# Two attentions and two feed-forwards on eight cores: the first attention split into its two query tiles, with the steps between the attentions laid into their loops

## The chip, the cores and the metric

The kernel runs on all 8 cores of one Trainium2 chip, in one launch, with no traffic between the cores. The metric is the device time in microseconds of the slowest core. A core has TensorE (PE, matmuls and transposes), VectorE (DVE), ScalarE (ACT), GpSimd (POOL) and SyncE (SP, which only issues DMAs here). Each works through its own queue in order; semaphores tie them together.

## What is computed

The input is x of (2, 1024, 128), float32. Four residual layers follow, each on a layer norm of x:

```python
x = x + attn_a(layernorm(x))   # 16 differential heads, causal over 1024 tokens
x = x + ffn(layernorm(x))      # x @ W.T plus one routed low-rank expert of four
x = x + attn_b(layernorm(x))   # per token: a 64 x 64 softmax over channels, 16 heads
x = x + ffn(layernorm(x))      # the same weights again

# attn_a, with 32 half heads of width 4 and values of width 8
att = softmax(where(causal, q @ k.T, -inf)); att = att[:, :, 0] - lam * att[:, :, 1]
out = att @ v; out = out * rsqrt(mean(out * out) + eps) * gamma; return 0.8 * out @ w_proj
# attn_b, for each token and head
w = softmax(where(j <= i, Q[i] * K[j], -inf)); attn[i] = sum_j w[i, j] * V[j]; return attn @ Wo + bo
# ffn
logits = l2norm(x @ Wp.T + bp) @ l2norm(sim) * scale; lw = softmax(logits)
return x @ W.T + lw[top1] * (x @ Wd[top1].T) @ Wu[top1].T
```

## The kernel before

Each core owns 256 of the 1024 queries of one batch (OWN): every fourth token, in two tiles of 128 partitions (TILES, x_all). Keys and values of all 1024 tokens are computed on each core. The program is a row of blocks, and at the end of a block all engines meet.

`phase_a1` (from L148) normalises all tokens, projects them, splits queries and keys into three bf16 parts, and SP and ACT spread these over partitions with many small DMAs. Groups of four half heads are spread in CHUNKS: groups 0 and 1 there, groups 2 and 3, and then 4 to 7, on SP's queue in `phase_a2`, before the large weights (L416).

`phase_a2` (from L295) is the loop of the first attention, eight groups. A group's operand rk is made by four pads (L535 on ACT, L580 on DVE): a copy of the spread keys times a row mask of one half head. Its maxima come in six units of 1024 columns, two for tile 0 (two half heads each, 512 keys) and four for tile 1 (1024 keys): matmuls L441, L446 and L459 into two banks, and a reduction on DVE (L572). GpSimd splits the negated maxima into three bf16 parts (L379, L382), PE turns them into rows (L468), DVE copies these into the queries' operand (L587), and only then may the group's scores start. Scores go through twelve steps of both tiles together (L490, L493, in three slots ST_SLOTS), ACT takes the exponential (L556), PE sums the values (L502) and ACT copies the result out (L530). Units for the next group and the one after are issued between the steps, by a table of steps (ITEM_STEPS). GpSimd also scales wqkv (L395) once the large weights are there.

`phase_a3` (from L642) divides, subtracts the second half head, normalises each head, projects and adds, for both tiles at once. `phase_f` (from L729) is a feed-forward for both tiles: statistics, transpose, routing (L838, L839), straight part (L843), choice, up part (L850), add (L805). It is called as f1 and f2. `stay_awake` (L131) issues idle matmuls into a spare bank while PE has nothing else.

`phase_b` (from L861) is the second attention. Its start computes queries, keys and values of tile 0 (L1131, L1132), running maxima and minima of the keys (scans, L981 and L983) and a bound m (L1000 to L1003). Then a loop of two tiles times 24 chunks: DVE multiplies queries with keys, four chunks ahead (L974), GpSimd subtracts m (L1067), ACT takes the exponential (L1103), DVE multiplies with the values (L1027), and PE adds both up by transposes (L1168). Chunks hold 256 to 2048 columns. The projections of tile 1 lie in tile 0's chunks, the output of tile 0 (L1009, L1182, L1014) in tile 1's.

What sets the order everywhere is the order in which the instructions of each engine are written.

## Time and profile before

| | us |
|---|---|
| median of 3 runs | 334.48 (333.67 to 334.49) |
| the profiled execution | 336.99 |
| its span on the slowest core (first to last instruction) | 335.1 |
| spans of all eight cores | 331.4 to 335.1 |
| PE, DVE, ACT, POOL busy | 275.8, 263.9, 155.9, 171.8 |

The span is what the rows below divide into stages. "Busy" is the sum over the whole span, and the stages have different limits, so each is read by itself. The granted clock is the share of TensorE's full clock. An engine's idle time is put down to what ended it.

### The profile page before, as it was taken

Reading aid. Unit: us, or ns where it says so; the run is one execution under the profiler, and the core shown is the slowest. Engines: PE = TensorE matmul, PEld = TensorE weight load, DVE = VectorE, ACT = ScalarE, POOL = GpSimd, SP = SyncE. Lnnn points to the kernel's source line nnn. Section 1 sums busy time; section 2 is a strip of 40 time slices with the busy share of each in tenths; the row PEclk is TensorE's granted clock in tenths of the full one; section 3 lists DMA queues with packets and bytes.
Section 4 is the critical chain, followed back from the end, with each engine's and each line's share of the span. In section 5 each row is a group of like instructions: output and inputs, shape, how many; then the busy total and the mean of one; then the engine's idle time right before and its main releaser. Section 6 shows DMA issues by size and latency. Waiting matters only on the chain. (4 is left out here: it accounts for less than half of the span.)

```text
span 335.1 us, 6348 instructions; the slowest of 8 cores (331.4 to 335.1 us)
## 1 busy us (share of the span) xinstructions
PE 275.8 (82%) x2653; PEld 202.8 (61%) x2667; DVE 263.9 (79%) x302; ACT 155.9 (47%) x236; POOL 171.8 (51%) x103
## 2 busy tenths in 40 slices
PE   0536799999998879890987998999697987999976
PEld 0322455555654535320977878778587986998953
DVE  1449899889872053289999999999999999999632
ACT  1256267778856502134344444467236444336312
POOL 2000111331011000007999999995999999999300
PEclk9987799999999995596799999999999999999995
DMA  6822781000000000000000000000000000000000
GB/s 180 159 64 71 109 258 68 2 2 5 2 5 3 2 0 0 1 0 0 2 0 0 2 0 2 2 0 3 0 0 2 0 2 0 2 0 2 0 3 16
DMA packets 4188, 8.10 MB, mean 24 GB/s; under 512 B 1248, under 2 KB 2336, under 8 KB 3904
## 3 DMA queue, kind: packets, MB, share of 16 engines
q1 hardware_dynamic: 3584, 6.91, 9.0%
q10 hardware_dynamic: 576, 0.79, 0.9%
q8 instruction: 21, 0.34, 0.4%
q14 instruction: 7, 0.06, 0.1%
HBM read 5.57 MB, written 0.13 MB: 17 GB/s over the span
## 5 line engine op out<-in xcount | busy, mean ns | idle before, releaser
L1067 POOL TENSOR_TENSOR b_p_ring<-b_p_ring,b_m 128x2048 f32<-128x2048 f32 (+7 forms) x48 | 156.2, 3289 | 53.1 <-DVE b_p_ring L974 53.1
L1103 ACT ACTIVATE b_p_ring<-b_p_ring 128x2048 f32<-128x2048 f32 (+7 forms) x48 | 66.8, 1415 | 84.7 <-POOL b_p_ring L1067 84.7
L1168 PE MATMUL b_ps<-k_first,b_p_ring 128*128 128x128 f32 (+3 forms) x576 | 72.8, 278 | 13.2 <-ACT b_p_ring L1103 13.2
L1027 DVE TENSOR_TENSOR b_ev_ring<-b_p_ring,b_ps 128x2048 f32<-128x2048 f32 (+7 forms) x48 | 79.0, 1653 | 1.1 <-ACT b_p_ring L1103 1.1
L974 DVE TENSOR_TENSOR b_p_ring<-b_ps,b_key 128x2048 f32<-128x2048 f32 (+7 forms) x48 | 79.2, 1658 | 0.0
L1168 PE MATMUL b_ps<-k_first,b_ev_ring 128*128 128x128 f32 (+3 forms) x576 | 71.5, 274 | 8.8 <-DVE b_ev_ring L1027 8.8
L1168 PEld LDWEIGHTS b_ps<-k_first,b_p_ring 128*128 128x128 f32 (+3 forms) x576 | 64.0, 137 | 16.4 <-ACT b_p_ring L1103 14.9
L1168 PEld LDWEIGHTS b_ps<-k_first,b_ev_ring 128*128 128x128 f32 (+3 forms) x576 | 62.1, 135 | 13.3 <-DVE b_ev_ring L1027 11.7
L572 DVE TENSOR_REDUCE a_negm<-a_ps 128x1 f32<-128x1024 f32 (+1 forms) x48 | 57.8, 1220 | 7.5 <-PE a_ps L459 5.6
L556 ACT ACTIVATE a_ex<-a_ps 128x512 f32<-128x512 f32 (+4 forms) x96 | 44.1, 490 | 28.2 <-PE a_ps L493 27.8
L379 POOL CAST a_mrows<-a_negm 128x8 bf16<-128x8 f32 x24 | 4.7, 197 | 64.5 <-DVE a_negm L572 58.2
L441 PE MATMUL a_ps<-rk,rq 128*128 128x384 bf16 (+1 forms) x82 | 23.5, 356 | 11.1 <-DVE rk L580 6.5
L502 PE MATMUL a_ps<-a_ex,v 128*32 128x32 f32 (+7 forms) x512 | 27.7, 291 | 1.9 <-ACT o_all L530 1.5
L490 PE MATMUL a_ps<-rq,rk 128*128 128x256 bf16 (+7 forms) x256 | 28.9, 230 | 0.0
L490 PEld LDWEIGHTS a_ps<-rq,rk 128*128 128x128 bf16 x256 | 13.9, 98 | 14.8 <-ACT a_ex L556 7.3
L493 PE MATMUL a_ps<-k_halves 128*128 128x64 bf16 (+1 forms) x96 | 19.3, 203 | 0.0
L1131 PE MATMUL b_ps<-k_wqkv,b_xt 128*128 128x512 f32 x32 | 18.1, 648 | 0.8 <-ACT b_xt L1117 0.4
L535 ACT ACTIVATE rk<-rk_all,k_small 96x1024 bf16<-96x1024 bf16 x15 | 16.8, 1137 | 2.4 <-DMA rk_all<-rows_k 2.1
L502 PEld LDWEIGHTS a_ps<-a_ex,v 128*32 128x32 f32 x512 | 10.9, 109 | 5.0 <-ACT a_ex L556 1.8
L441 PEld LDWEIGHTS a_ps<-rk,rq 128*128 128x128 bf16 x96 | 6.4, 99 | 11.8 <-issue 8.3
L459 PE MATMUL a_ps<-rk,rq 96*32 96x128 bf16 x256 | 12.7, 234 | 0.0
L270 PE MATMUL a_ps_t<-k_first,a_xn 128*128 128x128 f32 x8 | 2.2, 454 | 12.5 <-DVE a_xn L117 12.5
(174 smaller groups left out, 219.5 us busy)
## 6 DMA issues: line engine op xcount, KB each, us to landing
k_wqkv<-in_wqkv SPq DMA_DIRECT2D x1, 2048.0 KB, 10.5
rk<-in_rk_rows SPq DMA_DIRECT2D x4, 256.0 KB, 11.0
rk_all<-rows_k SPq DMA_DIRECT2D x12, 64.0 KB, 2.3
rk_all<-rows_k SPq DMA_DIRECT2D x6, 128.0 KB, 4.8
a_x_keys<-in_x_keys SPq DMA_DIRECT2D x2, 256.0 KB, 6.8
k_wo<-in_wo SPq DMA_DIRECT2D x1, 512.0 KB, 10.3
k_small<-in_small ACTq DMA_DIRECT2D x1, 419.5 KB, 7.7
k_halves<-in_halves SPq DMA_DIRECT2D x1, 352.0 KB, 11.3
```

Of the source, the lines that this page charges most:

```text
L441: nc.tensor.matmul(dst[:, 512 * at + c:512 * at + hi], rq[:, n, t * P:(t + 1) * P], rk[:, n % RK_SLOTS, hh, c:hi], start=True, stop=False, ...
L490: nc.tensor.matmul(dst[:, i * w:(i + 1) * w], rk[:, n % RK_SLOTS, hh, kb * P:(kb + 1) * P], rq[:, n, lo:OWN], start=i == 0, stop=False, sk ...
L493: nc.tensor.matmul(diagonal, k["ident_b"][:], k["mask_k"][:, 0:len(heads), :], start=False, stop=True, skip_group_check=True).then_inc(st_ ...
L502: last = nc.tensor.matmul(ps[32 * hh:32 * hh + 32, O_BANK, lo:OWN], v1[:, kb, 2 * n + hh // 2:2 * n + hh // 2 + 2, :].rearrange("p n c -> ...
L556: nc.scalar.activation(ex[:, (NB * n + kb) % EX_SLOTS, heads[0]:heads[-1] + 1, 0:w], src, ACT.Exp).then_inc(exp_done.sem, 1)
L572: nc.vector.tensor_reduce(negm[:, n % 2, t, heads[0]:heads[-1] + 1], src, X, ALU.max, negate=True).then_inc(item_taken.sem, 1)
L974: nc.vector.tensor_tensor(chunk(p_ring, c), over_rows(ps[:, Q_BANK], c), over_queries(key[:, buf, j0:j0 + ROWS, :], c), ALU.mult).then_inc ...
L1027: nc.vector.tensor_tensor(chunk(ev_ring, c), chunk(p_ring, c), over_queries(values(c), c), ALU.mult).then_inc(ev_done.sem, 1)
L1067: nc.gpsimd.tensor_tensor(pc, pc, over_rows(m[:, half].rearrange("p i h -> p (i h)"), c), ALU.subtract).then_inc(shifted.sem, 1)
L1103: nc.scalar.activation(pc, pc, ACT.Exp).then_inc(exp_done.sem, 1)
L1131: nc.tensor.matmul(ps[:, bank], xt[:, buf], k["wqkv"][:, i, cols], start=True, stop=False)
L1168: last = nc.tensor.matmul(ps[0:width, bank, b // IB * P:(b // IB + 1) * P], rows[:, r, b:hi].rearrange("p i h -> p (i h)"), k["ident"][:], ...
```

## The change

The first attention's loop runs over 16 runs instead of 8 groups: the eight groups of tile 0 first (four key blocks each), then those of tile 1 (eight blocks). A run's scores step holds four half heads and at most 128 queries, in two slots; exponentials have six. rk is kept for all eight groups, so its constant rows are loaded eight times, four of them later, on SP between two chunks of spreads. Pads are of 512 columns: tile 0's by ACT and DVE, tile 1's second half by ACT and GpSimd.

All steps of `phase_a3`, `phase_f` and the start of `phase_b` become methods for one tile (`Small`, `Second`). Tile 0's go through a function `side`, called at each step: now(s) is step s of tile 1's 64. The rest of the first attention, the first feed-forward and the start of the second attention are thus laid into tile 1's runs. Tile 1's go into the start and the first chunks of the second attention's loop, and the last feed-forward of tile 0 into the chunks 8 to 20 of tile 1. After the loop only tile 1's last feed-forward is left. `stay_awake` is called nowhere any more; the small statistics steps give way to bn_aggr; the bias of the routing is added on DVE; of the five blocks after `phase_a1`, each closed by a meeting of all engines, two remain.

The core of the diff:

```diff
-            for slot in range(RK_SLOTS):
-                sp.dma_start(rk[M_ROW:, slot], a["rk_rows"]).then_inc(loaded_rows, 16)
+            for n in range(FIRST_ROWS_LOADED):
+                sp.dma_start(rk[M_ROW:, n], a["rk_rows"]).then_inc(loaded_rows, 16)
...
+class Small:
+
+
+    def __init__(self, nc, ctx, x_all, o_all, k):
...
+    def vector_pairs(self, dve, t):
+        nc = self.nc
+        dve.wait_ge(self.heads_read.sem, self.heads_read.at(t, 2))
+        pairs = self.oh[:].rearrange("p (n s) c -> p n s c", s=2)
+        self.vector.mark(nc.vector.scalar_tensor_tensor(self.o[:], pairs[:, :, 1, :], self.k["minus_lam"][:], pairs[:, :, 0, :], ALU.mult, ALU.add))
+        self.vector.wait(dve)
+        self.vector.mark(nc.vector.tensor_tensor(self.o_squares[:], self.o[:], self.o[:], ALU.mult))
+        self.vector.wait(dve)
+        self.vector.mark(nc.vector.tensor_reduce(self.ms[:, 0, :], self.o_squares[:], X, ALU.add))
+        self.vector.wait(dve)
+        nc.vector.tensor_scalar(self.ms[:, 1, :], self.ms[:, 0, :], 1.0 / A_V, EPS, ALU.mult, ALU.add).then_inc(self.ms_ready.sem, 1)
...
+    def vector_stats(self, dve, q, t):
+        nc = self.nc
+        self.vector.wait(dve)
+        self.vector.mark(nc.vector.bn_stats(self.bn[:], self.x[:, t, :]))
+        self.vector.wait(dve)
+        nc.vector.bn_aggr(self.mv[:], self.bn[:]).then_inc(self.stats_ready.sem, 1)
...
+    def scalar_root(self, act, q):
+        act.wait_ge(self.stats_ready.sem, self.stats_ready.at(q, 1))
+        self.nc.scalar.activation(self.root[:, 0:1], self.mv[:, 1:2], ACT.Ln, bias=self.k["eps"][:]).then_inc(self.root_ready.sem, 1)
+        act.wait_ge(self.root_ready.sem, self.root_ready.at(q, 1))
+        self.nc.scalar.activation(self.root[:, 1:2], self.root[:, 0:1], ACT.Exp, scale=-0.5).then_inc(self.root_ready.sem, 1)
...
+    def pe_xnT(self, pe, q, bank):
+        pe.wait_ge(self.xn_ready.sem, self.xn_ready.at(q, 1))
+        self.nc.tensor.transpose(bank[:, 0:P], self.xn[:], self.k["ident"][:]).then_inc(self.xnT_psum.sem, 1)
...
+    def pe_route(self, pe, q, bank):
+        pe.wait_ge(self.xnT_ready.sem, self.xnT_ready.at(q, 1))
+        self.nc.tensor.matmul(bank[:, 0:ROUTE], self.xnT[:], self.k["wroute"][:], start=True, stop=True).then_inc(self.r_psum.sem, 1)
...
+    def vector_logits(self, dve, q, bank):
+        nc, i, r = self.nc, ROUTE_OF_NORM[q], self.r
+        dve.wait_ge(self.r_psum.sem, self.r_psum.at(i, 1))
+        nc.vector.tensor_tensor(self.pr[:], bank[:, DOWN:ROUTE], self.k["brow"][:, DOWN:ROUTE], ALU.add).then_inc(self.pr_ready.sem, 1)
...
+        EX_SLOTS = 6
+        ex = sb("ex", [P, EX_SLOTS, 4, P])
...
+        SMALL_BANK, ST_BANK, ST_SLOTS, O_BANK, ITEM_BANK = 0, 1, 2, 3, 4
+        bank = ps[:, SMALL_BANK]
+
+        RUNS = TILES * GROUPS
+        UNITS = (((0, 1), (2, 3)), ((0,), (1,), (2,), (3,)))
+        tile_of = lambda g: g // GROUPS
+        group_of = lambda g: g % GROUPS
+        blocks_of = lambda g: FT * (tile_of(g) + 1)
...
+        def items_at(g, at):
+
+            here = []
+            if g == -1:
+                return [("max", 0, 0), ("max", 0, 1), ("max", 1, 0), ("rows", 0, 0), ("max", 1, 1)]
+            if g + 1 < RUNS and at == (4 if blocks_of(g) == NB else 3):
+                here.append(("rows", g + 1, 0))
+            if g + 2 < RUNS:
+                units = len(UNITS[tile_of(g + 2)])
+                every = blocks_of(g) // units
+                if at % every == every - 1:
+                    here.append(("max", g + 2, at // every))
+            return here
...
+            for g in range(RUNS):
+                split(g)
+                if g == 2:
                     pool.wait_ge(const_step.sem, 11)
                     nc.gpsimd.tensor_scalar(k["w_proj"][:], k["w_proj"][:], k["gamma8"][:], None, ALU.mult).then_inc(ready.sem, 1)
-                if n == 3:
+                if g == 4:
...
                     pool.wait_ge(large_loaded.sem, 16 * len(LARGE))
                     nc.gpsimd.tensor_scalar(k["wqkv"][:, 0, :], k["wqkv"][:, 0, :], 0.125, None, ALU.mult).then_inc(scaled.sem, 1)
                     nc.gpsimd.tensor_scalar(k["bias"][0:HID // 32, :], k["bias"][0:HID // 32, :], 0.125, None, ALU.mult).then_inc(scaled.sem, 1)
                     pool.wait_ge(scaled.sem, 2)
...
+                p = g + 2
+                if GROUPS <= p < RUNS:
+                    for hh in (0, 1):
+                        pad(p, hh)
...
+                if chunk == 1:
+                    for n in range(FIRST_ROWS_LOADED, GROUPS):
+                        sp.dma_start(rk[M_ROW:, n], a["rk_rows"]).then_inc(later_rows, 16)
...
+            def scores(g, kb):
+                s, t, n = base_of(g) + kb, tile_of(g), group_of(g)
+                if kb == 0:
+                    pe.wait_ge(rows_added.sem, g + 1)
                 if s >= ST_SLOTS:
                     pe.wait_ge(exp_done.sem, s - ST_SLOTS + 1)
-                lo = first_query(kb)
-                w = OWN - lo
-                dst = ps[:, ST_BANK + s % ST_SLOTS, 0:len(heads) * w]
-
-                for i, hh in enumerate(heads):
-                    nc.tensor.matmul(dst[:, i * w:(i + 1) * w], rk[:, n % RK_SLOTS, hh, kb * P:(kb + 1) * P], rq[:, n, lo:OWN],
-                                     start=i == 0, stop=False, skip_group_check=True)
-                diagonal = dst.rearrange("p (h w) -> p h w", w=w)[:, :, 0:OWN_OF_BLOCK]
-                nc.tensor.matmul(diagonal, k["ident_b"][:], k["mask_k"][:, 0:len(heads), :],
-                                 start=False, stop=True, skip_group_check=True).then_inc(st_psum.sem, 1)
-
-            def values(n, kb):
-                pe.wait_ge(exp_done.sem, exp_done.at(n, last_step[kb] + 1))
-                if kb == 0 and n >= 1:
-                    pe.wait_ge(o_copied.sem, n)
-                lo = first_query(kb)
+                lo = first_query(g, kb)
+                w = P - lo
+                dst = ps[:, ST_BANK + s % ST_SLOTS, 0:4 * w]
+                crossed = kb * OWN_OF_BLOCK >= t * P
                 for hh in range(4):
-                    last = nc.tensor.matmul(ps[32 * hh:32 * hh + 32, O_BANK, lo:OWN],
+                    last = nc.tensor.matmul(dst[:, hh * w:(hh + 1) * w], rk[:, n, hh, kb * P:(kb + 1) * P], rq[:, n, t * P + lo:(t + 1) * P],
+                                            start=hh == 0, stop=not crossed and hh == 3, skip_group_check=True)
+                if crossed:
+                    diagonal = dst.rearrange("p (h w) -> p h w", w=w)[:, :, 0:OWN_OF_BLOCK]
+                    last = nc.tensor.matmul(diagonal, k["ident_b"][:], k["mask_k"][:], start=False, stop=True, skip_group_check=True)
+                last.then_inc(st_psum.sem, 1)
...
+                if now(4):
+                    pe.wait_ge(o_copied.sem, 8)
+                    pe.wait_ge(small.heads_read.sem, small.heads_read.at(0, 1))
+                    small.pe_heads(pe, 0, 1, bank)
+                if now(10):
+                    small.pe_nT(pe, 0, bank)
+                if now(12):
+                    pe.wait_ge(ready.sem, 2)
+                    small.pe_y(pe, 0, bank)
+                if now(18):
+                    small.pe_xnT(pe, F1_0, bank)
...
+                if now(39):
+                    pe.wait_ge(bias_moved, 48)
+                    pe.wait_ge(scaled.sem, 2)
+                    pe.wait_ge(small.xnT_ready.sem, small.xnT_ready.at(B_0, 1))
+                    second.pe_keys(pe, 0, 0, bank)
+                if now(41):
+                    second.pe_keys(pe, 0, 1, bank)
+                if now(44):
+                    second.pe_keys_by_head(pe, 0, 0, bank)
+                if now(48):
+                    second.pe_keys_by_head(pe, 0, 1, bank)
+                if now(52):
+                    pe.wait_ge(second.scan_done.sem, second.scan_done.at(0, 4))
+                    second.linear(bank, 0, 0, 0).then_inc(second.q_psum.sem, 1)
...
+            for g in range(RUNS):
+                for at in range(blocks_of(g)):
+                    scores(g, at)
+                    side(g, at)
+                    for one in items_at(g, at):
+                        item(*one)
+                    if at % 2 == 1:
+                        if at >= 3:
+                            values(g, at - 3)
+                            values(g, at - 2)
+                        elif g >= 1:
+                            values(g - 1, blocks_of(g - 1) - 2)
+                            values(g - 1, blocks_of(g - 1) - 1)
...
+                    if at == 2 and g >= 1:
+                        copy_o(g - 1)
+                    act.wait_ge(st_psum.sem, e + 1)
+                    if e >= EX_SLOTS:
+                        act.wait_ge(values_done.sem, e - EX_SLOTS + 1)
+                    w = P - first_query(g, at)
+                    src = ps[:, ST_BANK + e % ST_SLOTS, 0:4 * w].rearrange("p (h w) -> p h w", w=w)
+                    nc.scalar.activation(ex[:, e % EX_SLOTS, :, 0:w], src, ACT.Exp).then_inc(exp_done.sem, 1)
+                    if g + 3 < RUNS and at in (0, blocks_of(g) // 2):
+                        pad(g + 3, 2 if at == 0 else 3)
+                    side(g, at)
...
+                    for one in items_at(g, at):
+                        item(*one)
+                    if g + 3 < GROUPS and at in (1, 3):
+                        pad(g + 3, at // 2)
+                    side(g, at)
...
+                if (it, c) == (0, 0):
+                    small.vector_logits(dve, F1_1, side_bank)
+                if (it, c) == (0, 2):
+                    small.vector_rank(dve, F1_1)
+                if (it, c) == (0, 4):
+                    small.vector_choose(dve, F1_1, side_bank)
+                if (it, c) == (0, 6):
+                    small.vector_routed(dve, F1_1, 1, side_bank)
+                    small.vector_stats(dve, B_1, 1)
+                if (it, c) == (0, 7):
+                    small.vector_norm(dve, B_1, 1)
+                    add_output_bias(1)
+                if (it, c) == (1, RESIDUAL_AT):
+                    small.vector_stats(dve, F2_0, 0)
+                if (it, c) == (1, RESIDUAL_AT + 2):
+                    small.vector_norm(dve, F2_0, 0)
+                if (it, c) == (1, 13):
+                    small.vector_logits(dve, F2_0, t_bank)
+                if (it, c) == (1, 15):
+                    small.vector_rank(dve, F2_0)
+                if (it, c) == (1, 17):
+                    small.vector_choose(dve, F2_0, t_bank)
+                if (it, c) == (1, 20):
+                    small.vector_routed(dve, F2_0, 0, t_bank)
...
+            multiply(0, 0, 0, True)
             for part in range(2):
-                scans(0, part, ACC_BANK + 2 + part)
-            maxima(0, 0)
-            dve.wait_ge(xnT_psum.sem, 1)
-            multiply(0, 0, 0, True)
-            nc.vector.tensor_tensor(x_all[:], x_all[:], k["bo"][:].unsqueeze(1).broadcast_to([P, TILES, D]),
-                                    ALU.add).then_inc(bo_added.sem, 1)
-            for c in range(1, AHEAD):
-                multiply(0, 0, c, True)
-            dve.wait_ge(bo_added.sem, 1)
+                small.vector_heads(dve, 1, part, (side_bank, side_bank2)[part])
+            small.vector_pairs(dve, 1)
+            multiply(0, 0, 1, True)
+            small.vector_scale(dve, 1)
+            add_output_bias(0)
+            multiply(0, 0, 2, True)
+            small.vector_y(dve, 1, side_bank)
+            small.vector_stats(dve, F1_1, 1)
+            multiply(0, 0, 3, True)
+            small.vector_norm(dve, F1_1, 1)
             all_tiles(tile)
             finish(TILES - 1, 1)
             residual(TILES - 1)
-            dve.wait_ge(added.sem, TILES)
+            small.vector_stats(dve, F2_1, 1)
+            small.vector_norm(dve, F2_1, 1)
+            small.vector_logits(dve, F2_1, t_bank)
+            small.vector_rank(dve, F2_1)
+            small.vector_choose(dve, F2_1, t_bank)
+            small.vector_routed(dve, F2_1, 1, side_bank)
...
+            small.scalar_rms(act, 1)
+            small.scalar_nT(act, 1, side_bank)
+            small.scalar_root(act, F1_1)
+            small.scalar_xnT(act, F1_1, side_bank, small.xnT[:])
...
+                if (it, c) == (1, 12):
+                    small.pe_route(pe, F2_0, t_bank)
+                if (it, c) == (1, 17):
+                    small.pe_down(pe, F2_0, t_bank)
+                if (it, c) == (1, 19):
+                    pe.wait_ge(small.down_ready.sem, small.down_ready.at(2, 1))
+                    small.pe_straight(pe, t_bank)
+                    small.pe_up(pe, F2_0, t_bank)
...
-        phase_a2(nc, a, t32, rows_q, rows_k, rq, rk_all, rk, v1, o_all, k, small_loaded, loaded_rows, queries_spread, keys_spread)
-        phase_a3(nc, x_all, o_all, k)
+        ps = ctx.enter_context(nc.psum_tensor("ps", [P, 8, 512], F32))
+        phase_first(nc, a, ps, t32, rows_q, rows_k, rq, rk_all, rk, v1, o_all, k, small, second, small_loaded, loaded_rows, queries_spread, keys_spread)
         ctx_a.close()
-        phase_f(nc, "f1", x_all, k, None)
-        phase_b(nc, x_all, k)
-        phase_f(nc, "f2", x_all, k, out)
+        phase_second(nc, ps, x_all, k, small, second, out)
```

## Rows read from the trace of the kernel before

**Rows 1.** Table of stages: us from:to, length, busy per engine, granted clock, DMA.
```profile
core 6: us, PE busy (x) PEld busy (x) DVE busy (x) ACT busy (x) POOL busy (x), PEclk, DMA share, GB/s
25.85:38.45 12.60, 8.61 (x83) 3.86 (x85) 11.30 (x16) 4.36 (x8) 0.97 (x5) 0.77 0.57 96
38.45:115.75 77.30, 73.19 (x1203) 43.06 (x1211) 56.77 (x64) 54.87 (x114) 11.87 (x43) 0.99 0.14 40
115.75:150.42 34.67, 29.96 (x98) 13.91 (x99) 16.91 (x49) 6.74 (x24) 0.00 (x0) 0.75 0.00 1
150.42:315.67 165.25, 142.85 (x1165) 127.05 (x1164) 164.01 (x115) 77.74 (x61) 156.19 (x48) 0.97 0.00 1
315.67:321.82 6.15, 5.82 (x51) 5.41 (x49) 0.99 (x3) 1.23 (x2) 0.00 (x0) 1.00 0.01 3
321.82:332.92 11.10, 8.55 (x30) 4.79 (x30) 3.99 (x22) 2.58 (x14) 0.00 (x0) 0.72 0.00 1
...
107.64:115.75 8.11, 6.83 (x124) 3.89 (x121) 0.00 (x0) 5.89 (x14) 0.00 (x0) 1.00 0.01 2
```

**Rows 2.** The same table for one steady group of four heads, first attention.
```profile
69.80:79.53 9.73, 9.55 (x162) 5.69 (x163) 8.55 (x10) 7.56 (x15) 2.08 (x10) 1.00 0.03 3
```

**Rows 3.** Timeline of TensorE in the steady part: start us, us, engine, line.
```profile
71.11 0.54 PE L441 MATMUL a_ps<-rk,rq 128*128 128x512 bf16 x2
...
71.71 0.24 PE L502 MATMUL a_ps<-a_ex,v 128*32 128x32 f32 x8
...
77.69 0.43 PE L502 MATMUL a_ps<-a_ex,v 128*32 128x128 f32 x8
...
78.04 0.26 PE L490 MATMUL a_ps<-rq,rk 128*128 128x32 bf16 x4
```

**Rows 4.** Groups by line, VectorE: forms, count; busy us, mean ns; idle before.
```profile
L1027 DVE TENSOR_TENSOR b_ev_ring<-b_p_ring,b_ps 128x2048 f32<-128x2048 f32 (+7 forms) x48 | 79.0, 1653 | 1.1 <-ACT b_p_ring L1103 1.1
...
L572 DVE TENSOR_REDUCE a_negm<-a_ps 128x1 f32<-128x1024 f32 (+1 forms) x48 | 57.8, 1220 | 7.5 <-PE a_ps L459 5.6
...
L1014 DVE TENSOR_TENSOR x_all<-b_ps,x_all 128x128 f32<-128x128 f32 x2 | 0.6, 286 | 1.2 <-PE b_ps L1182 1.2
...
L787 DVE TENSOR_TENSOR f_g<-f_ps,f_r 128x8 f32<-128x8 f32 x2 | 0.3, 166 | 0.1
```

**Rows 5.** Timeline around split 7, and the group of GpSimd that scales wqkv.
```profile
98.49 3.86 DVE L572 TENSOR_REDUCE a_negm<-a_ps 128x1 f32<-128x1024 f32 x3 [0.99 <-PE a_ps L459]
...
103.54 0.19 POOL L379 CAST a_mrows<-a_negm 128x8 bf16<-128x8 f32 x1
...
103.88 0.27 PE L468 MATMUL a_ps<-k_halves,a_mrows 128*128 128x128 bf16 x2 [0.42 <-POOL a_mrows L379]
...
L395 POOL TENSOR_SCALAR k_wqkv<-k_wqkv 128x1024 f32<-128x1024 f32 x1 | 2.9, 2896 | 0.1
```

**Rows 6.** SP's DMA issues (start us, us), and two windows of the table of stages.
```profile
31.81 3.79 SPq L141 DMA_DIRECT2D rk_all<-rows_k  x6
41.05 0.58 SPq L416 DMA_DIRECT2D k_wqkv<-in_wqkv  x1
...
8.00:16.00 8.00, 3.45 (x10) 2.24 (x11) 3.93 (x19) 1.59 (x4) 0.00 (x0) 1.00 0.95 173
...
48.00:52.00 4.00, 3.86 (x69) 2.27 (x64) 3.65 (x10) 3.22 (x7) 0.00 (x0) 1.00 0.85 341
```

**Rows 7.** Timeline of TensorE around one projection of the second loop.
```profile
192.78 1.02 PE L1131 MATMUL b_ps<-k_wqkv,b_xt 128*128 128x512 f32 x2
...
194.05 1.53 PE L1168 MATMUL b_ps<-k_first,b_ev_ring 128*128 128x128 f32 x12
```

**Rows 8.** Timeline of the start of the second loop, ScalarE and VectorE.
```profile
157.44 2.22 ACT L1103 ACTIVATE b_p_ring<-b_p_ring 128x2048 f32<-128x2048 f32 x2 [4.49 <-POOL b_p_ring L1067]
...
159.46 2.29 DVE L1027 TENSOR_TENSOR b_ev_ring<-b_p_ring,b_ps 128x2048 f32<-128x2048 f32 x1 [1.09 <-ACT b_p_ring L1103]
```

**Rows 9.** Chain that ended last, in order of time: start us, us, what.
```profile
328.55 2.13 PE f_ps L131 x5
```

1005 lines of the change are left out of this document (520 added, 485 removed).

## Prediction

> **What bounds the kernel now.** I read the cores first (331.4 to 335.1 us, no die apart), then the table of stages, then the timelines inside each stage. The stages are in [rows 1]: a start-up of 12.60 us, the first attention's loop of 77.30, a stretch of 34.67 in which the rest of the first attention, the first feed-forward and the start of the second attention stand one behind the other, the second attention's loop of 165.25, its tail of 6.15, the last feed-forward of 11.10, and 2.18 of output transfer up to the span of 335.1. Three things are to be seen there. In the first loop TensorE is the bound: a steady group of four heads takes 9.73 us, with PE busy 9.55 of them, VectorE 8.55 and ScalarE 7.56 [rows 2]. In the 34.67 us no engine is the bound; it is one chain of small steps, and PE's 29.96 there are mostly idle matmuls that keep it awake. In the second loop VectorE is the bound: 164.01 of 165.25 busy [rows 1], with one wait of 1.1 us before its first ev product (L1027) [rows 4]; GpSimd has 156.19, PE 142.85.
>
> So what leaves the 34.67 is pure gain only if it lands where the engine that runs it has room. It does not: the tile 0 part lands in a loop bound by PE, the tile 1 part in a loop bound by VectorE. The sum is a balance of these.
>
> All sums are made against the profiled span of 335.1 us. The median of the runs shown is 334.48, 0.6 lower; I take the difference in span off the median.
>
> **Start-up.** Scores of group 0 begin 12.6 us after the first maxima matmul (25.85 to 38.45 [rows 1]), since all six maxima units of both tiles come first. Now a run is one tile of one group, and run 0 needs two units. Two reductions of 1.22 us [rows 4] (back to back they start 1.13 to 1.16 apart), two half pads between them, the split (reduction ending 102.35, PE released 103.88: 1.53 us [rows 5]), the copied rows and one more unit at the low clock of this stretch (0.77 granted on average [rows 1]) give first scores at 33.3 instead of 38.45: 5.1 earlier. This is no gain by itself: the same units are done later, on PE.
>
> **The first loop on PE.** Per group before, from the distances of starts: a 1024-wide maxima unit of tile 1 0.60 (71.11 to 71.71), values of 128 queries 0.35 (77.69 to 78.04) [rows 3]; a tile 0 unit, with eight own-block matmuls instead of four, 0.66. Values of the eight widths 256 to 32 cost 0.57, 0.49, 0.44, 0.41, 0.35, 0.28, 0.22, 0.17 = 2.93, so there is a fixed part of some 0.12. After, tile 0 has 0.35 + 0.28 + 0.22 + 0.17 = 1.02 and tile 1 four more of 0.35: 2.42, sum 3.44, +0.51 per group. Scores are what remains of the 9.55, some 2.7, and stay as they are, since their columns do (4,608 and 1,024 of the diagonal); split by tile 0.89 and 1.81; I add 0.04 for their 16 more short matmuls. So +0.55 x 8 = 4.4 us of PE that didn't exist.
>
> Tile 0 run: PE 0.89 scores + 1.02 values + 1.32 two units + 0.1 = 3.33. But its chain is longer: last unit issued, reduction 1.4, split 1.53, rows, next last unit 0.7, makes 3.7. I take 3.75 for runs 1 to 5, 4.2 for run 0 at the low clock, and 5.3 for runs 6 and 7, which issue four tile 1 units (four reductions at 1.13 plus 0.4 of rows and pads on VectorE). Tile 1 run: 1.81 + 2.42 + 2.40 + 0.10 = 6.73 on PE; with the 2% of gaps that the steady group has and the ping-pong of two score slots instead of three, 7.0. Runs 14 and 15 issue no units; the last group before took 8.1 us (107.64 to 115.75 [rows 1]) with 5.6 us of scores and values in it; I take 5.4 and 5.8.
>
> **Two stalls that the reordering brings.** (1) Four loads of 256 KB (later rows of rk) are put on SP's queue between the spreads of groups 2 and 3 and those of groups 4 to 7. The last spreads were issued from 31.81 on and the large weights at 41.05 [rows 6]. The loads cost SP 4 x 0.67 = 2.7 us, and at the rate of the stretch that loaded such rows (173 GB/s at a DMA share of 0.95 [rows 6]) 1 MB takes 5.8 us. So keys of group 4 land near 44.5 instead of 40. ScalarE and VectorE now pad group 4 in run 1, near 38 us, and both wait in order: behind ScalarE's pad stand the exponentials of run 1, behind VectorE's the rows of run 2. Run 1 would end at 41.25 and ends, with the backlog and a colder PE, near 48.2: stall 6.9 (bounds 4 and 9). (2) The large weights are issued 2.7 later and land near 56; GpSimd waits for them after split 4 (54), then scales for 2.9 + 0.3 [rows 5], so split 5 is ready at 60.7 and due at 58.3: 2.4 (bounds 0 and 5). The two GpSimd pads for tile 1 (1024 columns took 2.9 us, so 512 near 1.6 each) make split and first unit of run 8 late: 0.8 (0 to 2).
>
> The Trainium skill, page "DMA: Bandwidth & Descriptors", section "Bandwidth", puts what one core can draw from HBM near 358 GB/s. The window that loads the large weights showed 341 GB/s, the one with the rk rows 173, so the trace agrees for the one and not for the other. By the page the four loads would take an estimated 2.9 us instead of 5.8, and the sum below would be about 3 us lower.
>
> **Side work of tile 0 in this loop.** On PE, by the same operations in the stretch of 34.67 and in the second loop: five projections of 512 columns at 1.27 each (192.78 to 194.05 [rows 7]), three before run 14 = 3.8; eight head transposes, fold, nT, y, two xnT, route, down, straight, up together 3.6. Of these 7.4, 0.9 fall in tile 0 runs, where the chain hides them: 6.5. Waits of PE for VectorE in this part: 0.8 (0 to 3), the xnT step behind a reduction. Two projections in run 14 add 1.9 there. VectorE's part (some 14 us with scans of 1.2 each and maxima) lies in runs 8 to 14, where it has 1.8 us spare in each and is idle in the last two; ScalarE's is smaller. If that cover is gone, VectorE's excess in runs 8 and 13, some 1 us each, shows.
>
> Sum: 33.3 + 4.2 + 3.75 + 6.9 = 48.2; + 4 x 3.75 = 63.2; + 2.4 + 0.8 = 66.4; + 2 x 5.3 = 77.0; + 6 x 7.0 = 119.0; + 6.5 + 0.8 = 126.3; run 14 with its projections 7.3, run 15 5.8: 139.4; block boundary 0.4 to 0.5: **the first product of the second loop at 139.8 instead of 150.42: 10.6 earlier.** The 34.67 are gone but 24 us came back.
>
> **The second loop.** It is bound by VectorE. Price of small steps: 128 columns 0.286, 8 columns 0.166 [rows 4], with about 0.03 to the next dependent one. bn_aggr isn't in the trace; between 0.16 (smallest step) and 0.29 (a 128-wide one), I take 0.25; a loss of nothing is excluded, since it is an instruction more on the chain. Before, ScalarE's first exponential began at 157.44 and VectorE's first ev product at 159.46 [rows 8], 9.04 after the first product. Now VectorE does heads, pairs, scale, bias, y, statistics and norm of tile 1 among its first four products (3.8 us, waits included), and ScalarE's first exponential stands behind the copy of xnT. Chain from the first product: 2.28, heads 1.2, pairs 1.2, product 0.4, scale and bias 0.7, product 2.28, y and statistics 0.9, product 0.95, norm 0.3 = 10.1, transpose and copy 0.75, exponential 2.05: ev product at 13.0, +3.9. Later in the loop: logits 0.6, rank 0.5, choose 0.75, routed 0.33, statistics 0.55, norm 0.35, bias 0.3 for tile 1 = 3.4; the same without bias for tile 0's last stage = 3.1; 0.4 for the pipelining that they break. Sum +10.8 (bounds 7 and 14). Tail: PE trails there (5.82 of 6.15 busy [rows 1]) and its last-stage matmuls of tile 0 lie near chunk 17 to 19: +0.5 (0 to 2).
>
> **The last stage** handles one tile: no block boundary (0.5), one bn_aggr for six small steps (0.6), one transpose, one routing matmul without its bias one (1.1 of 1.8), no wait for idle matmuls (2.13 us of them are on the chain, 0.4 of it beyond the choice [rows 9]), one up matmul (0.6), shorter copies and accumulations (0.7): 11.10 - 3.9 = 7.2, with PE at its low clock as before. Output 2.2 as before.
>
> **Total** 139.8 + 176.1 + 6.6 + 7.2 + 2.2 = 331.9, 3.2 below 335.1; on the median, 331.3 us.
>
> **Rivals.**
> R1, the stalls are not there (the spreads land in time, or the pads' wait is short): 6.9 + 2.4 + 0.8 fall to some 2: 323 us. For: where the large weights load, 341 GB/s are moved [rows 6], so 1 MB in 3 us isn't impossible. Against: SP's issue times alone cost 2.7.
> R2, slower: the first loop becomes bound by hand-overs between PE, ScalarE and VectorE, because runs are 4 and 8 steps short, with two score slots and one rows step each. Each of 16 runs adds a fixed 0.6 us beyond my values (place: PE's wait for an exponential or for the copied rows at a run's start): +9.6, 341 us. It decides from +0.2 us per run: that takes away my gain. For: ScalarE's load per tile 1 run is 5.4 us of 7.0, and before, each 9.73 already had waits of PE for it. Against: PE was at 98% in spite of them.
> R3, the change doesn't do what it says in the second loop: the tile 1 chain stalls VectorE at each cross-engine step (13 of them at some 0.5 us), so +6 beyond my 10.8: 337 us. Against: each step is placed one or two chunks (2 to 4 us) after the one that feeds it.
> R4, balance at zero: gain and cost equal within 1 us: 334.5.
>
> **How the numbers follow.** A difference of 0.3% (1 us) is about what a measurement of this kernel can tell from none. My forecast (327 to 333.4): 0.41. R1 (below 327): 0.11. R4: 0.15. R2: 0.23; R3: 0.10. Faster 0.52, same 0.15, slower 0.33. The forecast is the likeliest, a small net of three large terms: -34.7 (the stretch), +24.1 (first loop), +11.3 (second loop and tail), -3.9 (last stage). The bounds of the terms give 322 to 343; with the forecast's own range 327 to 333.4, the range that leaves out 2 in 10 is 323.5 to 340.
>
> **What would show it.** Right: no PE-idle stretch between the loops; in the first loop ScalarE and VectorE waiting for the spread keys near 38 to 45 us; tile 1 runs at 7.0; first product near 140; second loop near 176, VectorE still over 98% busy; the last stage near 7.2. Wrong: tile 1 runs over 7.5 with PE idle before L490's successor waiting for ScalarE (R2); no wait at the pads (R1); VectorE idle in the second loop for PE or ScalarE (R3).

## The result, and the profile after

The changed kernel takes 362.72 us (median of 4 runs, 361.99 to 365.29); the kernel before took 334.48 beside it. The ratio is 1.0867, 95% interval 1.0795 to 1.0939: 8.7% slower, where 1% faster was forecast and the slowest rival said 341. The profiled execution has a span of 360.2 us on core 0. The few executions of any kernel here in which the cores of one die show a lower granted clock and a longer span are left out of its median, and the ratios with their 95% intervals compare means.

The table of stages of the kernel after (us from:to, length, busy time of each engine, granted clock, DMA share, GB/s): from the first maxima unit, from just ahead of the first exponential, from the first product of the second loop, its tail, the last stage, the output.

```profile
core 0: us, PE busy (x) PEld busy (x) DVE busy (x) ACT busy (x) POOL busy (x), PEclk, DMA share, GB/s
25.30:34.20 8.90, 5.99 (x54) 2.86 (x55) 6.34 (x14) 2.66 (x8) 0.97 (x5) 0.50 0.38 78
34.20:145.69 111.49, 91.75 (x1636) 58.56 (x1634) 74.34 (x110) 64.35 (x156) 44.14 (x99) 0.94 0.19 43
145.69:344.06 198.37, 156.31 (x1192) 135.43 (x1193) 195.49 (x154) 82.81 (x86) 156.51 (x48) 0.91 0.01 1
344.06:350.75 6.69, 6.29 (x56) 5.86 (x54) 0.98 (x3) 1.23 (x2) 0.00 (x0) 1.00 0.00 0
350.75:358.22 7.47, 2.86 (x8) 1.71 (x8) 2.69 (x14) 2.14 (x10) 0.00 (x0) 0.60 0.00 0
358.22:360.20 1.98, 0.00 (x0) 0.00 (x0) 0.00 (x0) 0.00 (x0) 0.00 (x0) 0.50 0.11 33
```

Against [rows 1]: the stretch of 34.67 us between the loops is gone, and the first product of the second loop comes at 145.69 instead of 150.42. The second loop has grown from 165.25 to 198.37. Tail, last stage and output are 6.69, 7.47 and 1.98 (6.65, 7.2 and 2.2 forecast). Set against the forecast of 331.9 for the span, the first product is 5.9 us late (139.8) and the second loop 22.3 us long (176.1); together they are all of the miss but 0.1.

VectorE is still the bound of the second loop: busy 195.49 of 198.37, and the waits that the profile books for it are 4.1 us ahead of the first product, 1.2 for y, 0.6 and 0.2. So the 22 us are booked as work. The groups by line of VectorE in the second loop (forms, count, busy us, mean ns, idle before) show where:

```profile
L437 DVE TENSOR_SCALAR s_xn<-x_all,s_mv,s_root 128x128 f32<-128x128 f32 x3 | 11.2, 3748 | 0.0
L491 DVE TENSOR_SCALAR s_g<-s_g,s_r 128x4 f32<-128x4 f32 x2 | 4.1, 2064 | 0.1
L386 DVE SCALAR_TENSOR_TENSOR s_o<-s_oh,k_minus_lam 128x128 f32<-128x128 f32 x1 | 3.7, 3708 | 0.0
L460 DVE TENSOR_SCALAR s_g<-s_pr,s_r 128x4 f32<-128x4 f32 x2 | 3.6, 1786 | 0.1
L472 DVE SCALAR_TENSOR_TENSOR s_g<-s_g,k_small 128x4 f32<-128x4 f32 x2 | 2.8, 1422 | 0.0
```

The two long groups of 48, the products and the ev products, did 79.2 and 79.0 us before (the second is L1027 in [rows 4]) and do 79.3 and 78.8 now. But a norm of 128 columns (L437), which takes 0.34 us where GpSimd is idle (in the last stage), takes 3.75 on average, and steps on 4 columns (L460, L472, L491) 1.4 to 2.1 instead of 0.15 to 0.29. Timeline of the kernel after, VectorE and GpSimd, at three such steps (start us, us, engine, line, operation):

```profile
148.06 4.50 POOL L1252 TENSOR_TENSOR b_p_ring<-b_p_ring,b_m 128x2048 f32<-128x2048 f32 x1 [12.79 <-DVE b_p_ring L1152]
...
149.00 3.71 DVE L386 SCALAR_TENSOR_TENSOR s_o<-s_oh,k_minus_lam 128x128 f32<-128x128 f32 x1
152.74 0.29 DVE L388 TENSOR_TENSOR s_o_squares<-s_o 128x128 f32<-128x128 f32 x1
...
159.87 2.03 DVE L437 TENSOR_SCALAR s_xn<-x_all,s_mv,s_root 128x128 f32<-128x128 f32 x1
...
294.94 4.01 POOL L1252 TENSOR_TENSOR b_p_ring<-b_p_ring,b_m 128x1792 f32<-128x1792 f32 x1
...
298.91 4.50 POOL L1252 TENSOR_TENSOR b_p_ring<-b_p_ring,b_m 128x2048 f32<-128x2048 f32 x1
...
296.86 6.62 DVE L437 TENSOR_SCALAR s_xn<-x_all,s_mv,s_root 128x128 f32<-128x128 f32 x1
```

The step L386 begins while GpSimd's subtraction runs and ends 0.15 us behind it (152.71 and 152.56). L388 behind it, also with both operands in SBUF but with GpSimd idle, takes 0.29. The norm at 296.86 lasts through the rest of one subtraction and the whole of the next (298.91 + 4.50 = 303.41) and ends with it. Over the loop the durations of L386, L402, L437, L460, L472, L491 and L597 exceed those of the same lines with GpSimd idle by 3.4, 0.5, 10.2, 3.1, 2.5, 3.6 and 0.3: 23.6 us. Not lengthened are the products and ev products, whose second tensor lies in PSUM, the tensor_reduce, bn_stats, and tensor_scalar on a single column (L470, 0.14).

In the first loop, the waits of the kernel after from 34 to 60 us (engine, line, waited for: us, times, longest) show the forecast stall at the pads:

```profile
ACT rk L894 <- DMA rk_all<-rows_k: 5.7, 1, 5.7
...
DVE rk L963 <- DMA rk_all<-rows_k: 3.4, 1, 3.4
```

### The profile page after: what moved, and what is told of

It reads as the page before. It is cut to its first block, busy times and chain, and to the rows that moved or that the text cites. A ratio compares the mean times of both kernels' runs of the same rounds, so it can differ in the third digit from the quotient of the medians.

```text
span 360.2 us, 7158 instructions; the slowest of 8 cores (356.9 to 360.2 us)
## 1 busy us (share of the span) xinstructions
PE 271.4 (75%) x2970; PEld 209.8 (58%) x2970; DVE 289.3 (80%) x328; ACT 161.1 (45%) x276; POOL 204.3 (57%) x159
## 4 chain that ended last, share of the span: by engine, by line
DVE 38%; PE 9%; issue 8%; ACT 2%; POOL 1%; DVEq 0%
DVE b_ev_ring L1207 16%; DVE b_p_ring L1152 14%; PE ps L1346 6%; POOL b_p_ring L1252 1%; DVE s_g L491 1%; ACT b_p_ring L1298 1%; DVE s_o L386 1%; DVE s_g L472 1%; DVE s_xn L437 1%; DVE b_kmax L574 1%; PE ps L1362 1%; DVE b_kmin L575 1%; DVE b_low L595 1%; DVE b_m L594 0%; DVE s_g L460 0%
## 5 line engine op out<-in xcount | busy, mean ns | idle before, releaser
L1252 POOL TENSOR_TENSOR b_p_ring<-b_p_ring,b_m 128x2048 f32<-128x2048 f32 (+7 forms) x48 | 156.5, 3290 | 48.2 <-DVE b_p_ring L1152 47.8
L1346 PE MATMUL ps<-k_first,b_ev_ring 128*128 128x128 f32 (+3 forms) x576 | 73.3, 278 | 14.0 <-DVE b_ev_ring L1207 14.0
L1152 DVE TENSOR_TENSOR b_p_ring<-ps,b_key 128x2048 f32<-128x2048 f32 (+7 forms) x48 | 79.3, 1655 | 4.1 <-PEq L603 4.1
L1207 DVE TENSOR_TENSOR b_ev_ring<-b_p_ring,ps 128x2048 f32<-128x2048 f32 (+7 forms) x48 | 78.8, 1651 | 0.6 <-ACT b_p_ring L1298 0.6
L957 DVE TENSOR_REDUCE a_negm<-ps 128x1 f32<-128x1024 f32 (+1 forms) x48 | 58.3, 1221 | 25.5 <-PE ps L772 25.2
L1346 PE MATMUL ps<-k_first,b_p_ring 128*128 128x128 f32 (+3 forms) x576 | 74.9, 283 | 1.9 <-ACT b_p_ring L1298 1.9
L1346 PEld LDWEIGHTS ps<-k_first,b_ev_ring 128*128 128x128 f32 (+3 forms) x576 | 63.7, 138 | 19.3 <-DVE b_ev_ring L1207 17.8
L1346 PEld LDWEIGHTS ps<-k_first,b_p_ring 128*128 128x128 f32 (+3 forms) x576 | 66.2, 141 | 4.3 <-ACT b_p_ring L1298 2.8
L942 ACT ACTIVATE a_ex<-ps 128x512 f32<-128x512 f32 (+1 forms) x96 | 45.1, 487 | 36.9 <-PE ps L803 25.7
L760 PE MATMUL ps<-rk,rq 128*128 128x512 bf16 (+1 forms) x96 | 28.2, 380 | 15.6 <-DVE rk L963 7.5
L799 PE MATMUL ps<-rq,rk 128*128 128x128 bf16 (+3 forms) x384 | 31.4, 213 | 8.8 <-ACT a_ex L942 8.6
L760 PEld LDWEIGHTS ps<-rk,rq 128*128 128x128 bf16 x96 | 6.8, 101 | 19.4 <-issue 11.9
```

The lines of the kernel that those rows point to most:

```text
L760: nc.tensor.matmul(dst[:, 512 * at + c:512 * at + hi], rq[:, n, t * P:(t + 1) * P], rk[:, n, hh, c:hi], start=True, stop=False, skip_group ...
L799: last = nc.tensor.matmul(dst[:, hh * w:(hh + 1) * w], rk[:, n, hh, kb * P:(kb + 1) * P], rq[:, n, t * P + lo:(t + 1) * P], start=hh == 0, ...
L942: nc.scalar.activation(ex[:, e % EX_SLOTS, :, 0:w], src, ACT.Exp).then_inc(exp_done.sem, 1)
L957: nc.vector.tensor_reduce(negm[:, g % 2, heads[0]:heads[-1] + 1], src, X, ALU.max, negate=True).then_inc(item_taken.sem, 1)
L1152: nc.vector.tensor_tensor(chunk(p_ring, c), over_rows(ps[:, Q_BANK], c), over_queries(key[:, buf, j0:j0 + ROWS, :], c), ALU.mult).then_inc ...
L1207: nc.vector.tensor_tensor(chunk(ev_ring, c), chunk(p_ring, c), over_queries(values(c), c), ALU.mult).then_inc(ev_done.sem, 1)
```

## The experiments

Theory, formed on this: some VectorE instructions, by the place and number of their operands, wait out the GpSimd instruction that is running, and the profile books that wait as their duration. Rival A: the long durations are waits for ScalarE or TensorE inside the chain (near to R3 of the prediction). Rival B: every short VectorE instruction beside GpSimd is slow.

**e1: the probe, in the kernel before.**
```diff
  nc.vector.tensor_tensor(chunk(ev_ring, c), chunk(p_ring, c), ...).then_inc(ev_done.sem, 1)
+ probe(it, c)      # it == 0, c = 1 to 14: one instruction into a scratch slice
+   0: tensor_scalar(into, one, by, by, subtract, mult)       1: same, from PSUM
+   2: scalar_tensor_tensor(into, one, by, two, mult, add)    3: tensor_tensor(into, one, bank_in_psum)
+   4: tensor_tensor(into, one, two)                          5: tensor_reduce(into[:, 0:1], one)
+   6: as 0 on 4 columns    7: as 0, output at stride 2       8: as 0 on 1 column
```


> The kernel before, with one extra small VectorE instruction after each of the first tile's ev products 1 to 14 in the second attention's loop, each on its own scratch slice, nothing else changed. Nine kinds, f32, 128 columns unless said: tensor_scalar from SBUF (twice), the same from PSUM, the same from SBUF with the output at stride 2 (twice), the same on 4 columns (twice) and on 1 column, scalar_tensor_tensor of two SBUF operands (twice), tensor_tensor of two SBUF operands (twice), tensor_tensor of one SBUF and one PSUM operand, tensor_reduce. Theory (a VectorE instruction of some kinds waits out the GpSimd instruction that is running, whatever stands around it): the tensor_scalar from SBUF on 128 and 4 columns and all with two SBUF operands end within 0.1 us of the end of a GpSimd subtraction and take 0.4 to 4.5 us, 2 on average; those with a PSUM operand, the reduction and the one column take 0.14 to 0.35 us. The stride 2 form is open: 0.3 if only a fast mode is concerned. Rival A (the long durations belong to the steps of the chain, that is to their waits for ScalarE or TensorE): all 14 take 0.35 us or less here, since none waits for another engine. Rival B (any short VectorE instruction beside GpSimd is slow): all are slow. The whole gets longer by about the sum of the 14 durations: by the theory some 14 to 20 us, by rival A 4.

One execution: 359.01 us, 24 more than the kernel before beside it (335.13); the 14 durations add up to 23.9, more than the 14 to 20 expected. Timeline of e1, VectorE (L997 is kind 1, L999 kind 2, L1001 3, L1005 5, L1011 6, L1009 8, L995 0, L1007 7, L1003 4) and two GpSimd subtractions:

```profile
167.18 0.40 DVE L997 TENSOR_SCALAR b_probed<-b_ps,k_minus_lam 128x128 f32<-128x128 f32 x1
...
169.22 4.54 DVE L999 SCALAR_TENSOR_TENSOR b_probed<-b_key,k_minus_lam 128x128 f32<-128x128 f32 x1
...
178.08 0.28 DVE L1001 TENSOR_TENSOR b_probed<-b_key,b_ps 128x128 f32<-128x128 f32 x1
...
185.13 0.28 DVE L1005 TENSOR_REDUCE b_probed<-b_key 128x1 f32<-128x128 f32 x1
...
188.12 3.44 DVE L1011 TENSOR_SCALAR b_probed<-b_key,k_minus_lam 128x4 f32<-128x4 f32 x1
...
201.70 0.26 DVE L1009 TENSOR_SCALAR b_probed<-b_key,k_minus_lam 128x1 f32<-128x1 f32 x1
...
206.28 2.80 DVE L995 TENSOR_SCALAR b_probed<-b_key,k_minus_lam 128x128 f32<-128x128 f32 x1
...
212.86 3.10 DVE L1007 TENSOR_SCALAR b_probed<-b_key,k_minus_lam 128x128 f32<-128x128 f32 x1
...
224.73 2.59 DVE L1003 TENSOR_TENSOR b_probed<-b_key 128x128 f32<-128x128 f32 x1
...
169.06 4.55 POOL L1095 TENSOR_TENSOR b_p_ring<-b_p_ring,b_m 128x2048 f32<-128x2048 f32 x1
...
222.63 4.54 POOL L1095 TENSOR_TENSOR b_p_ring<-b_p_ring,b_m 128x2048 f32<-128x2048 f32 x1 [6.75 <-DVE b_p_ring L975]
```

By kind, this is what the theory said: with all tensors in SBUF and GpSimd running 1.1 to 4.5 us, with one in PSUM, reduced, or on one column 0.26 to 0.40. L999 ends at 173.76, GpSimd's subtraction at 173.61; L1003 at 227.32 and 227.17; all eight that were held end 0.03 to 0.15 us behind the subtraction. Two of the exposed probes took 0.28 and 0.34: one began 0.01 us ahead of GpSimd's instruction, the other met none. The subtraction that began 0.01 us behind the first of them took 3.05 us, the three others of its size 2.92 to 2.95, so GpSimd lost some 0.1 us there. An output at stride 2 doesn't help (2.59 and 3.10). No probe waits for another engine, so rival A is out as the cause, and rival B by the PSUM and reduction forms.

**e2: GpSimd short, in the kernel after.**
```diff
- pc = chunk(p_ring, c)
+ pc = chunk(p_ring, c)[:, 0:1, 0:2]       # and the same slice of m
```


> The kernel after, with GpSimd's subtraction in the second attention cut to 32 of its up to 2048 columns; the rest of the subtraction is left out. Same waits, same order. It is read for the durations of the small VectorE steps alone. Theory: with GpSimd busy a few per cent, the steps that took 1.5 to 6.6 us (pairs, scale, norms, shift of the logits, rank, choice) take 0.15 to 0.35 us each and the 24 us that they had too much are gone. Rival A (waits for other engines booked as duration): they stay as long, since ScalarE and TensorE are as before.

The same steps with the same waits around them, timeline of e2 on VectorE (the last norm is the one that took 6.62):

```profile
151.05 0.35 DVE L386 SCALAR_TENSOR_TENSOR s_o<-s_oh,k_minus_lam 128x128 f32<-128x128 f32 x1
...
163.88 0.23 DVE L460 TENSOR_SCALAR s_g<-s_pr,s_r 128x4 f32<-128x4 f32 x1
...
285.30 0.34 DVE L437 TENSOR_SCALAR s_xn<-x_all,s_mv,s_root 128x128 f32<-128x128 f32 x1
```

The excess is gone. The whole took 340.14 us in its one execution, 22.6 less, but its GpSimd work is not the kernel's.

**e3 and e5: the side steps in other forms.**
```diff
  # scales, bias and rank constants: ScalarE writes them to PSUM
- tensor_scalar(xn, x, mean, rstd, subtract, mult)
+ scalar_tensor_tensor(xn, x, mean, rstd_in_psum.broadcast_to([P, D]), subtract, mult)
- scalar_tensor_tensor(o, oh_odd, minus_lam, oh_even, mult, add); tensor_tensor(o_squares, o, o, mult)
+ tensor_reduce(o, oh as "p n c s", X, add)    # minus_lam is in the odd heads; squares by ScalarE
- tensor_tensor(low, q, lowest); tensor_tensor(m, low, m, max)      # low in SBUF
+ the same with low in PSUM, as in the kernel before
  # rank, choice, scale, bias of tile 1: one of the two tensors in PSUM
```


> The kernel after, with the small VectorE steps of the second attention's loop put into forms that have one operand in PSUM or only one tensor operand: the scales and the constants go to PSUM through ScalarE, the norm and the shifted logits become scalar_tensor_tensor with one PSUM operand, the pair sum becomes a reduction, its squares go to ScalarE, the half maxima go through PSUM as in the kernel before. Work per step is the same within 0.3 us, order and placing stay. Theory: the excess of these steps, 24 us in the profile of after, falls to 2 or less, the second loop takes 175 to 178 instead of 198.4, the time is 339 to 343. Rival A: the steps stay long, the time is 360 to 365. Rival C (VectorE gains but GpSimd, which these instructions held, is now late): the second loop at 185 to 190 with VectorE waiting for ScalarE behind GpSimd, the time about 352.

e3: 340.09 us (ratio to before 1.0135, 1.0093 to 1.0177); in it the expert was chosen from logits added in another order, so that some tokens had none, which changes values and not work. Its second form with the choice exact:

> The experiment of the side steps in other forms once more, with the logits' sum written to PSUM too, so that the choice of expert is exact: one step of 0.2 us more per feed-forward tile in the second loop. The theory of waiting out GpSimd says: as there, 339.5 to 342, all small VectorE steps of that loop under 0.45 us. What is still missing to the kernel before, some 5 us, is then in the first loop.

e5: 341.80 us (1.0213, 1.0175 to 1.0251), 20.9 below the kernel after. The second loop of e5 in the table of stages:

```profile
146.50:323.30 176.80, 150.96 (x1192) 130.98 (x1191) 171.73 (x156) 83.84 (x90) 156.22 (x48) 0.96 0.01 1
```

176.80 instead of 198.37, against 176.1 forecast. No step of 256 columns or fewer is over 0.42 us. VectorE now shows a wait of 3.6 us for y, which was 1.2 while L386 stood in front of it: part of the time given back came out as a wait. The first ev product comes 15.1 us after the first product (19.0 in the kernel after; 13.0 was forecast).

**e4: the rows of rk behind the last spreads** (kernel after).
```diff
-                 if chunk == 1:
+                 if chunk == len(CHUNKS) - 1:
                      for n in range(FIRST_ROWS_LOADED, GROUPS):
```


> The kernel after, with the four 256 KB loads of the rows of rk on SyncE's queue put behind the spreads of groups 4 to 7 instead of ahead of them. Theory: keys of group 4 land 4 to 6 us earlier (near 41 instead of 46.4), ScalarE's 5.7 us wait at its pad falls below 1, run 2 starts near 45.5 instead of 50.7; the loads themselves land near 47, before the first maxima of run 4 need them; of the 5 us some 3 to 5 stay at the end: 358 to 360. Rival D (TensorE at its low clock is the bound up to run 2 anyway, so that the wait only covers it): run 2 starts at 49.5 or later and the time is over 361.

363.23 us (1.0827, 1.0788 to 1.0866): nothing gained. ScalarE's wait at the pad is gone and run 2's first exponential comes at 46.44 instead of 50.74, but then TensorE waits for the rows, 4.17 us ahead of the first unit of run 4; timeline of e4, TensorE:

```profile
50.80 0.82 PE L760 MATMUL ps<-rk,rq 128*128 128x384 bf16 x2 [4.17 <-DMA rk<-in_rk_rows]
```

In both places on this queue something waits for the megabyte; the place only chose who. Half of the expectation (keys earlier) held, the other half (rows in time) failed. Rival D is out too, since run 2 began 4.3 us earlier: the time stayed over 361 for another reason.

**e6, e7, e8, on top of e5.**
```diff
  # e6: ScalarE's queue, behind pad(1, 3)
+                 for n in range(FIRST_ROWS_LOADED, GROUPS) if p == 1 else ():
+                     act.dma_start(rk[M_ROW:, n], a["rk_rows"]).then_inc(later_rows, 16)
  # e7: transposed maxima ("rows") of tile 0's runs in the small bank; in words:
- the two pairs of banks by turns over all items
+ the two pairs of banks by turns over the maxima units; two side steps on TensorE ahead of the item of their step
  # e8: both
```


> The kernel with the side steps in other forms, and the four 256 KB loads of rk rows issued from ScalarE's queue behind its second pair of pads (near 26 us, where the table of transfers shows the queues half empty) instead of from SyncE's between the spreads. Theory (these 1 MB cost what they displace when they move beside the last spreads; put behind them they only moved the wait from the keys to the rows): now neither is waited for over 1 us, run 2 begins near 46 instead of 50.7, the time falls by 3 to 5 us, to 335 to 338. Rival D (TensorE at its low clock bounds runs 0 to 3): run 2 begins at 49 or later, under 1.5 us gained. Rival E (the transfers now delay the spreads of groups 2 and 3): first scores later by 1 to 4 us, and nothing gained.

e6: 338.05 us (1.0095, 1.0063 to 1.0126), 3.8 below e5. Run 2 begins at 45.93 (first exponential) instead of 51.40. But a wait at the pads is still there, against the expectation: ScalarE waits 8.1 us for spread keys, now until 33.18, ahead of the first exponential (34.94, 35.08 in e5).

> The kernel with the side steps in other forms, and in tile 0's runs the transposed maxima (the rows item, 128 columns) in the small bank instead of one of the two pairs of PSUM banks, so that the maxima units take the two pairs by turns. Theory (a tile 0 run takes 4.6 us and not 3.75 because both its units, each 0.83, and both their reductions, each 1.23, follow one another: unit 1 waits for the reduction of unit 0, since the rows item stands between them on the other pair): a run falls to 3.7 to 4.0, VectorE's wait for a unit vanishes, 4 to 5 us less in all, 335 to 337. Rival F (the run is bound by the split chain: reduction, split 1.3, rows, copy, scores): it stays at 4.4 or more, and the time within 1 us of the one without.

e7: 339.87 us (1.0148, 1.0122 to 1.0175), 1.9 below e5, not 4 to 5. Run 3 took 3.50 on the profiled core and 4.1 on the seven others, and runs 4 and 5 took 4.4 and 5.5: the bank was not the whole of it.

> All three: side steps in other forms, rows of rk loaded early, the rows item in its own bank. Theory: the gains add up, since the stall stands at runs 1 and 2 and the shorter runs are 2 to 7: 329 to 333, 2 to 6 us below the kernel before. If the shorter runs only wait for the large weights (they landed near 54 us before GpSimd scales them in run 4), the sum is 2 to 3 us short of that.

e8: 336.44 us (1.0059, 1.0033 to 1.0086), 5.4 below e5: about the sum of e6 and e7 (5.7), but short of what was expected. In the profiled execution the first exponential comes at 37.82, on the median of its cores at 35.7 (e7 32.9): the early loads push the first spreads back. GpSimd holds split 5 until it has scaled the weights (2.77 us, from 55.22).

**e9: the start order** (on top of e5; in words; the later steps of the chain and the keys of the second tile move with it).
```diff
- y, stats, multiply(3), norm ahead of the loop; logits, rank, choose, routed at c = 0, 2, 4, 6
+ multiply(3), loop; y and stats at c = 0, norm at 1, logits 3, rank 5, choose 7, routed 9
```


> The kernel with the side steps in other forms, and at the start of the second loop the statistics, norm and what follows of tile 1's feed-forward moved behind the first ev products (y and statistics after ev product 0, norm after 1, logits after 3, rank after 5, choice after 7, routed after 9; the keys of the second tile two chunks later), so that VectorE doesn't wait for y (3.6 us) and ScalarE's first exponential doesn't stand behind the copies of tile 1's chain. Theory: the first ev product starts 4 us earlier after the first product (11 instead of 15.2 us), the second loop takes 173 instead of 176.8, the time falls to 338 to 339.5. Rival G (the steps moved wait for TensorE and ScalarE at their new places as long): within 1 us of the 342.3 before it.

337.83 us (1.0074, 1.005 to 1.0097), 4.0 below e5. The first ev product comes 9.9 us after the first product (e5: 15.1; before: 9.04 [rows 8]), and VectorE has no wait left in that part. The second loop takes 172.5 us instead of 176.8, so rival G is out.

**e10, e11, e12: all together.**

> All that the runs pointed to: side steps in other forms, start order as in the run beside it, the rows item in its own bank, one of the four loads of rk rows early on ScalarE's queue and three behind the last spreads on SyncE's, and GpSimd's scaling of the query weights moved from run 4 to two halves behind the splits of runs 7 and 8. Theory: no stall over 1 us at the pads, runs 2 to 5 near 4.0 each, first product near 141, second loop 173: 330 to 333, below the kernel before (335.1) by 0.6 to 1.5%. If the loads collide with the spreads again, the first product is near 144 and the time 334 to 336, no faster than before.

e10: 331.17 us (0.9862, 0.9838 to 0.9887): below the kernel before by 1.4%. Its details are not all as expected: runs 3 and 4 still took 4.3, run 2 took 7.2 and run 5 5.5, where 4.0 was expected, and ScalarE waits 4.0 and 2.4 us at its pads. The timeline of the kernel after shows the ring of a tile 0 run:

```profile
59.10 1.23 DVE L957 TENSOR_REDUCE a_negm<-ps 128x2 f32<-128x1024 f32 x1 [0.36 <-PE ps L772]
...
60.24 0.34 DVE L963 TENSOR_SCALAR rk<-rk_all,k_small 96x512 bf16<-96x512 bf16 x1
...
60.68 0.48 PE L760 MATMUL ps<-rk,rq 128*128 128x384 bf16 x2 [0.64 <-issue]
...
61.55 1.22 DVE L957 TENSOR_REDUCE a_negm<-ps 128x2 f32<-128x1024 f32 x1 [0.97 <-PE ps L772]
...
62.83 0.11 PEld L760 LDWEIGHTS ps<-rk,rq 128*128 128x128 bf16 x2 [0.84 <-DVE a_negm L957]
...
63.72 1.22 DVE L957 TENSOR_REDUCE a_negm<-ps 128x2 f32<-128x1024 f32 x1 [0.35 <-PE ps L772]
```

Reduction to 60.33, VectorE's pad to 60.58, the next run's first unit at 60.68, its reduction to 62.77, the second unit at 62.83, the next reduction at 63.72: each waits for the one ahead, 4.6 us a run.
```diff
+                     if g + 3 < GROUPS and at in (1, 3):
+                         pad(g + 3, at // 2)
                      for one in items_at(g, at):
                          item(*one)
-                     if g + 3 < GROUPS and at in (1, 3):
-                         pad(g + 3, at // 2)
```


> The kernel with all repairs, and in tile 0's runs VectorE's half pad put ahead of the item of its step (before: behind the reduction of the run's last unit, and TensorE's first unit of the next run started 0.1 us after that pad's end). Theory (a tile 0 run is a ring: last unit, reduction 1.23, pad 0.34, first unit of the next run; taken apart, what remains is 3.5, TensorE's own work): runs 3 and 4 fall from 4.3 to 3.5 to 3.8, runs 6 and 7 stay; 1 to 2 us less, 329 to 330.5. Rival F (the split chain through GpSimd is the ring): runs 3 and 4 stay over 4.1, the time within 0.7 us of 331.2.

> The same with the rows item back in the maxima units' banks, everything else as beside it. Theory (both rings count: with the shared bank unit 1 waits for the reduction of unit 0 whatever the pads do): runs 3 and 4 at 4.3 to 4.6, the time 1.5 to 3 us above the run beside it. If the pad alone was the ring: runs at 3.5 to 3.8 and no difference.

e11: 328.23 us (0.9798, 0.9767 to 0.9828). First exponentials of runs 3, 4 and 5, timeline of e11 on ScalarE:

```profile
50.70 0.60 ACT L1008 ACTIVATE a_ex<-ps 128x512 f32<-128x512 f32 x1 [2.62 <-PE ps L864]
...
54.19 0.60 ACT L1008 ACTIVATE a_ex<-ps 128x512 f32<-128x512 f32 x1 [0.71 <-PE ps L864]
...
58.02 0.60 ACT L1008 ACTIVATE a_ex<-ps 128x512 f32<-128x512 f32 x1 [1.04 <-PE ps L864]
```

Runs 3 and 4 take 3.49 and 3.83, of which TensorE is busy 3.20 and 3.32: near its own work. Run 2 takes 6.5 here and 4.05 on three of the eight cores; what holds it stays open.

e12 (shared bank, pads first): 331.48 us from two executions (0.9896, 0.9856 to 0.9936), 3.3 above e11. On six of its eight cores runs 3 and 4 take 3.83 each, against 3.67 on six cores of e11, and run 6 takes 7.26, against 5.97 on five, while run 5 mostly takes 3.83, against 4.40. So it is neither 4.3 to 4.6 nor no difference: with the pads first the shared bank costs 0.16 us in such a run and some 0.7 in runs 5 and 6 together, and the pad was the larger part of the ring. That is less than the 3.3 us. By the span of the median core, e12 has 325.6 and 326.4, e11 324.3 to 325.4, so some 1 to 2 us are the bank's; the rest lies in the slowest core (in e12's profile 330.8 on one and 324.3 to 326.1 on the others, and one run lasts 7.3 us on it), and its cause stays open.

The second loop of e11:

```profile
138.40:310.90 172.50, 149.04 (x1192) 129.24 (x1191) 171.52 (x156) 84.05 (x90) 156.17 (x48) 0.98 0.01 2
```

172.50, 7.3 more than before [rows 1], for 34.67 us of chain taken out.

## Why the prediction was wrong

**The step that failed** is the price of small steps in the second loop: "128 columns 0.286, 8 columns 0.166 [rows 4]", and with it the +10.8 worked out from them. The later steps of the loop were counted well, but the +3.9 of the start was a second, smaller miss. With forms that don't meet GpSimd, e5 gives 176.8 against 176.1, and part of that nearness is luck: its first ev product comes 15.1 us after the first product, +6.1 and not +3.9, as the sum of the chain left out the wait for y (3.6 us in e5), while the rest of the loop cost 5.4 and not 6.9. e9, whose start costs 0.9, gives 172.5, so 6.4 for the rest. (The terms of the chain up to the norm add up to 10.2, not 10.1; the 13.0 is right.) In the kernel after, the first ev product comes at +9.9.

The two rows priced another case. Both take their first tensor from PSUM, and L787 ran in a stage in which GpSimd had nothing to do ([rows 1]: POOL 0.00 from 115.75 to 150.42). The change moved steps with all tensors in SBUF, which had run in that stage, beside an engine that is busy 156 of 165 us. They cost 23.6 us more, by duration.

What the runs show is this. A small VectorE instruction with two tensors in SBUF, or a tensor_scalar from SBUF to SBUF on 4 columns or more, waits out the GpSimd subtraction that is running; e1 lists the forms, e2 shows the steps short without it, and e5 gives 21.6 of the 22.3 us back. The Trainium skill states it on its page "SBUF — State Buffer", section "Who interferes with whom": a VectorE instruction with two SBUF inputs, or in a mode that uses two ports (which tensor_scalar from SBUF to SBUF can enter), contends with GpSimd, and "Whoever issues first gets the shared pair for the whole instruction; the other fully blocks (not throttle)". By this trace that holds for VectorE behind GpSimd, up to 6.62 us for a step of 0.34. It was a rule that spoke against the change, and the prediction did not weigh it.

**First loop, +5.9**, part by part. First scores 33.72 (33.3 forecast): right. Stall 1: ScalarE waits 5.7 us for the keys, which land near 46.4 (44.5); run 2 begins at 49.99 (48.2). The mechanism was right, 1.4 too little. The issues of the four loads took SP 1.97 us, not 2.7. Stall 2, the large weights: not there, since stall 1 had made the runs late and GpSimd's scaling began at 57.17, straight behind split 4. Its mechanism comes out once stall 1 is smaller: in e6 and e8 GpSimd waits 1.45 and 0.97 us for these loads and then scales for 2.77. Runs 2 to 5 took 18.6 in all and not 15 + 2.4: the "3.75" for a tile 0 run missed the ring over the pads and the shared banks (4.6; e11 makes it 3.5 to 3.8 in runs 3 and 4). Runs 6 and 7: 12.6 for 11.4. Runs 8 to 13 with their side work: 49.9 for 49.3, right; 7.0 for a run with little beside it is what the run from 97.3 to 104.3 shows. Runs 14 and 15 with the boundary: 14.6 for 13.5.

**Tail, last stage, output**: 6.69, 7.47, 1.98 for 6.65, 7.2, 2.2.

**The rate of the loads.** From 40.2 to 50.7 us the profile after has 223 GB/s at a DMA share of 1.05; the four loads took 5.4 us from issue to landing (median), so the 5.8 worked out from the rows was near. The 2.9 us estimated from the Trainium skill, page "DMA: Bandwidth & Descriptors", section "Bandwidth", was not reached here.

**The rivals.** R1 (no stalls) fell with the 5.7 us wait. R2 had its size half right (5.9 of 9.6 us) and its place wrong: most of TensorE's waits from 34 to 146 us, beside the stall, stand at the maxima units (L760, 6.9 us), behind reductions and pads, and 3.2 us at the score slots. R3 named the right loop with the wrong mechanism: VectorE's waits for other engines in the loop are 2 us, the rest was duration.

## What to carry to other kernels

Before small steps are moved beside a busy GpSimd, look where the tensors of each lie. One of two in PSUM, a reduction, or a single column was never lengthened here; two in SBUF, or tensor_scalar from SBUF to SBUF, cost up to the rest of GpSimd's instruction, and once the next one too. The price of a step is to be taken from a row with the same neighbours, not only the same shape. And the sign of such a contention is a duration that varies from one execution of a line to the next (0.34 to 6.62 us), as no view of waits shows it. The change itself was worth having once this was met: its form in e11, with all the repairs, is 2.0% faster than the kernel before.

## What was not expected of the hardware

An exposed instruction can wait through two GpSimd instructions that follow on each other, as at 296.86, where it didn't get in between. A step on 4 columns was held as 128 columns were (3.44 us in e1). The wait seems to go on to TensorE's clock, as these rows have it, though no run tests it alone. The table of stages of the kernel after, around the norm of 6.62 us:

```profile
290.00:296.80 6.80, 5.09 (x45) 4.55 (x43) 6.80 (x4) 3.26 (x2) 6.80 (x3) 1.00 0.01 2
296.80:303.60 6.80, 1.97 (x16) 1.73 (x16) 6.80 (x3) 0.14 (x1) 6.61 (x2) 0.81 0.00 0
303.60:307.00 3.40, 1.71 (x3) 0.69 (x3) 3.40 (x2) 2.88 (x3) 1.24 (x1) 0.50 0.00 0
307.00:311.00 4.00, 4.00 (x15) 2.82 (x15) 3.96 (x5) 0.78 (x1) 3.31 (x1) 0.50 0.00 0
311.00:315.00 4.00, 4.00 (x38) 3.96 (x37) 4.00 (x4) 0.00 (x0) 1.25 (x1) 0.97 0.01 2
```

TensorE has 5.09 of 6.80 us busy at full clock (2.4 GHz), then only 1.97 of 6.80 while VectorE is held, and gets half (1.2 GHz) from then to past 311, though busy all the time from 307. The second loop's mean is 0.91 for 0.97 before [rows 1], 0.96 in e5 and 0.98 in e11.

And one pad of 0.34 us, ahead of or behind a reduction in VectorE's order, was worth 2.9 us (e10 to e11).
